# A four-layer model on eight cores: weights fetched at other times, and products in another order, in the second and third layers

### Which function is being tuned?

```python
# second layer, attention (16 differential heads) ...
q, k = _split_qk(x @ Wq.T, b, n) * SCALE, _split_qk(x @ Wk.T, b, n)
att = softmax(einsum('bnqd,bnkd->bnqk', q, k))          # over the heads of one token
diff = att[:, :, :H, :H] - lam * att[:, :, H:, H:]
out = einsum('bnah,bhnd->bnad', diff, v); out = out * rsqrt(mean(out * out) + EPS) * (1.0 - LAM_INIT)
return out.reshape(b, n, DIM) @ Wo.T + bo
# ... cross-attention: the mean over time of a decayed scan of the context, one row for all tokens
summary = mean(einsum('btd,ed->bte', scan(K, kv @ W_in.T + b_in), W_out) + b_out, axis=1)
y = Z + summary; return layernorm(y) * gamma + beta
# ... feed-forward with ternary weights: w -> clip(round(w / mean|w|), -1, 1) * mean|w|, x -> 8 bits
h = silu(bit_linear(x, w_gate)) * bit_linear(x, w_up)
return bit_linear(rms_norm(h, ln_weight), w_down)
# third layer: causal attention with rope ...
q, k, v = split(x @ Wqkv.T + bqkv, 3); att = softmax(where(causal, rope(q) @ rope(k).T * scale, -inf))
return (att @ v) @ Wo.T + bo
# ... latent cross-attention over the context, then
mixed = einsum('btd,rde->bte', x, factors) / sqrt(8) + bias     # 8 factors of 512x512: their sum is used
```

### What was edited?

The first ternary weight (gate) is fetched in the first layer's program, as are two small tensors. The attention's and the summary's steps of the second layer stand in another order on all engines, the two biases enter by products or from other places, gate products for all columns come before those of up, and down's products go by inner halves. In the third layer the fused weight becomes four, two of them loaded at the summary's end; the value product comes after the first turn, the softmax takes its exponentials and sums per head on ScalarE, and heads come out turned. The eight factors are summed by accumulating transfers in two halves.

```diff
@@ first layer, sync
+            sp.dma_start(g.l1_lq, d["l1a_l"]).then_inc(g.l1_small_in, 16)
+            sp.dma_start(g.l1_decay[:, 0:1], d["l1x_decay"]).then_inc(g.l1_small_in, 16)
             load(sp, g, d, "l1x_win", "l1x_wout")
+
+
+            sp.wait_ge(s["step_used"], CHUNKS * len(DVE_STEPS))
+            sp.wait_ge(s["sign_used"], CHUNKS * len(ACT_STEPS))
+            load(sp, g, d, "l1f_gate")
...
@@ l1_attn, tensor
-        keep_clock(pe, g, bank[7])
+        keep_clock(pe, g, bank[7], 6)
...
         rows_matmul(pe, Q, xnT, w[:, :, 0:D]).then_inc(s["proj"], 1)
+        next(summary)
         rows_matmul(pe, K, xnT, w[:, :, D:2 * D]).then_inc(s["proj"], 1)
         next(summary)
         pe.wait_ge(g.l1a_values_in, 16)
         rows_matmul(pe, V, xnT, w[:, :, 2 * D:3 * D]).then_inc(s["proj"], 1)
-        next(summary)
+        ternary.totals(pe, 0)
...
             ins.then_inc(s["scores"], 1)
-        ternary.totals(pe, 0)
-
+        next(summary)
+        next(summary)
...
+            if n == 0:
+                ternary.totals(pe, 1)
         ins.then_inc(s["heads"], 1)
         next(summary)
-        next(summary)
+        pe.wait_ge(s["bo_in"], 16)
+        for n, cols in enumerate(HALVES):
+            pe.matmul(Y[n][0:S, cols], g.ones[0:1, 0:S], bo[:, cols], start=True, stop=False)
         pe.wait_ge(s["o_out"], 1)
         turn_rows(pe, g, o[:].rearrange("p h v -> p (h v)"), TURNED, s["o_turned"], n=P)
-        ternary.totals(pe, 1)
         pe.wait_ge(s["out_in"], 16)
         pe.wait_ge(s["oT"], 1)
-        halves_matmul(pe, Y, oT, wo, s["y"])
+        for n, cols in enumerate(HALVES):
+            rows_matmul(pe, Y[n][0:S, cols], oT, wo[:, :, cols], first=False).then_inc(s["y"], 1)
...
@@ l1_attn, scalar
-        ternary.abs_sums(act, 0, range(0, 6))
+        ternary.abs_sums(act, 0, [1, 2, 3])
+        ternary.abs_sums(act, 1, [0, 1, 2])
         exps(act, 0)
-        ternary.abs_sums(act, 0, range(6, 8))
-        ternary.abs_sums(act, 1, range(0, 2))
+        next(summary)
         exps(act, 1)
-        ternary.rounds(act, 0, range(0, 3))
         next(summary)
-        ternary.rounds(act, 0, range(3, 4))
-        ternary.abs_sums(act, 1, range(2, 4))
-        next(summary)
-        ternary.abs_sums(act, 1, range(4, 8))
+        ternary.abs_sums(act, 1, [3])
+        ternary.rounds(act, 0, range(4))
+        ternary.rounds(act, 1, [0])
...
@@ l1_ffn, vector: after the second half of the 8-bit rows
-            ternary.trims(dve, 2, (2 * n, 2 * n + 1))
+        ternary.trims(dve, 2, [3, 0, 1])
...
@@ l1_ffn, tensor
         for f in range(NF):
-            cols = slice(f * FN, (f + 1) * FN)
-            if f == 2:
-                ternary.totals(pe, 2)
-                pe.wait_ge(tern_sems["means"], 3)
-            rows_matmul(pe, bank[2 * f][0:S, :], qT, tern_gate[:, :, cols])
-            if f == 0:
-                pe.wait_ge(tern_sems["tern"], 2 * PARTS)
-            rows_matmul(pe, bank[2 * f + 1][0:S, :], qT, tern_up[:, :, cols]).then_inc(s["up"], 1)
+            rows_matmul(pe, bank[2 * f][0:S, :], qT, tern_gate[:, :, f * FN:(f + 1) * FN]).then_inc(s["gates"], 1)
+        pe.wait_ge(tern_sems["means"], 3)
+
+        for c in range(DC):
+            pe.wait_ge(tern_sems["tern"], PARTS + c + 1)
+            for f in range(NF):
+                ins = pe.matmul(bank[2 * f + 1][0:S, :], qT[:, c, :], tern_up[:, c, f * FN:(f + 1) * FN], start=c == 0, stop=c == DC - 1)
...
-        for at, cols in enumerate(HALVES):
-            for k, n in enumerate(INNER):
-                chunks = range(n * IC // 2, (n + 1) * IC // 2)
-
-                pe.wait_ge(tern_sems["tern"], (3 * PARTS - 2, 3 * PARTS)[k])
-                pe.wait_ge(s["hT"], k + 1)
+        for k, n in enumerate(INNER):
+            chunks = range(n * IC // 2, (n + 1) * IC // 2)
+            pe.wait_ge(tern_sems["tern"], (3 * PARTS - 2, 3 * PARTS)[k])
+            pe.wait_ge(s["hT"], k + 1)
+            for at, cols in enumerate(HALVES):
...
@@ l1, sync
-                ternary.fetch(sp, 0)
                 ternary.fetch(sp, 1)
...
-                sp.wait_ge(ternary.s["tern"], 3 * ternary.PARTS)
-                load(sp, g, d, "l2a_w", "l2a_wo")
+                sp.wait_ge(summary_sems["spread"], 1)
+                load(sp, g, d, "l2a_wv", "l2a_wo")
+                sp.wait_ge(ternary.s["tern"], 2 * ternary.PARTS)
+                load(sp, g, d, "l2a_wq", "l2a_wk")
...
@@ l2_attn, tensor
-        next(context)
+        turn_qk(0)
+        pe.wait_ge(g.weight_in["l2a_wv"], g.weight_all["l2a_wv"])
+        rows_matmul(pe, bank[3][0:S, :], xnT, w[2]).then_inc(s["proj"], 1)
+        turn_qk(1)
...
-                ins = pe.matmul(HEADS[0:S, cols], eT[:, at, :], v[:, cols], start=True, stop=True)
-        ins.then_inc(s["heads"], 1)
-        pe.wait_ge(s["o_out"], 1)
-        turn_rows(pe, g, o.rearrange("p h e -> p (h e)"), TURNED, s["o_turned"])
+                ins = pe.matmul(HEADS[HD * n:HD * n + HD, k * S:(k + 1) * S], v[:, hd * HD:(hd + 1) * HD], eT[:, at, :],
+                                start=True, stop=True)
...
@@ l2_xattn, gpsimd
-        pool.wait_ge(g.factor_in[0], 16)
+
         for r in range(1, 8):
-            pool.wait_ge(g.factor_in[r], 16)
-            pool.tensor_tensor(g.factor[0][:], g.factor[0][:], g.factor[r][:], ALU.add).then_inc(g.factor_added, 1)
-            pool.wait_ge(g.factor_added, r)
+            for half in range(2):
+                rows = slice(64 * half, 64 * half + 64)
+                if r == 1:
+                    pool.wait_ge(g.factor_in[half], 16)
+                else:
+                    pool.wait_ge(g.factor_added[half], 16 * (r - 1))
+                pool.dma_start(g.factor[rows], d["l2f_factors"][r, rows], accum_op=ALU.add).then_inc(g.factor_added[half], 16)
```

More of the change, by code:

```diff
@@ L1093, in tensor @@
             ins.then_inc(s["scores"], 1)
-        ternary.totals(pe, 0)
+        next(summary)
+        next(summary)
+        pe.matmul(HEADS[:, IN_BLOCK * H:], g.ident[:], dT[:, IN_BLOCK:, :].rearrange("p t h -> p (t h)"), start=True, stop=True)
         pe.wait_ge(s["squares"], 3)
@@ L1098, in tensor, with scalar @@
             pe.wait_ge(s["shares"], n + 1)
-            for t in part if n == 0 else range(part.start, SLOTS):
+            for t in part:
                 for b in range(BLOCKS):
                     ins = pe.matmul(HEADS[block(b), t * H:(t + 1) * H], vT[block(b), t, :], dT[block(b), t, :], start=True, stop=True)
+            if n == 0:
+                ternary.totals(pe, 1)
         ins.then_inc(s["heads"], 1)
         next(summary)
-        next(summary)
+        pe.wait_ge(s["bo_in"], 16)
+        for n, cols in enumerate(HALVES):
+            pe.matmul(Y[n][0:S, cols], g.ones[0:1, 0:S], bo[:, cols], start=True, stop=False)
         pe.wait_ge(s["o_out"], 1)
         turn_rows(pe, g, o[:].rearrange("p h v -> p (h v)"), TURNED, s["o_turned"], n=P)
-        ternary.totals(pe, 1)
         pe.wait_ge(s["out_in"], 16)
         pe.wait_ge(s["oT"], 1)
-        halves_matmul(pe, Y, oT, wo, s["y"])
+        for n, cols in enumerate(HALVES):
+            rows_matmul(pe, Y[n][0:S, cols], oT, wo[:, :, cols], first=False).then_inc(s["y"], 1)
+    def scalar(act, summary, ternary):
         next(summary)
-    def scalar(act, summary, ternary):
+        ternary.abs_sums(act, 0, [0])
         act.wait_ge(s["xn_turned"], 1)
@@ L1241, in scalar @@
         yield
-    return sync, late_sync, vector, tensor, scalar, s
+    return sync, vector, tensor, scalar, s
 def l1_xattn(nc, g, d, ctx, summary_sems):
@@ L1299 @@
     NAMES = ("gate", "up", "down")
[L1300 to L1301 removed]
+    PARTS = 4
+    PW = DC * L1F_I // 4
     def __init__(self, nc, g, d, ctx):
@@ L1397, in l1_ffn @@
     hq = rest[0:S, 2 * D:2 * D + I // 2].bitcast(BF16)
-    gated = [rest[0:S, 2 * D + I // 2 + n * FN:2 * D + I // 2 + (n + 1) * FN] for n in range(2)]
+    gated = [rest[0:S, at:at + FN] for at in (2 * D + I // 2, 2 * D + I // 2 + FN, 0, FN)]
     hT = rest[:, 2 * D + I // 2 + 2 * FN:][:, 0:IC * S // 2].bitcast(BF16).rearrange("p (c t) -> p c t", c=IC)
@@ L1406, in l1_ffn @@
     hm = L.sb("hm", [S, 5 + 2 * NF])
-    s = L.sems("row_scales lnw_in var rstd xn q q_turned qT up gate hidden scaled square mean_sq rms hq h_turned hT y "
+    s = L.sems("row_scales lnw_in var rstd xn q q_turned qT gates ups gate hidden scaled square mean_sq rms hq h_turned hT y "
                "x_done dve_link stats")
@@ L1435, in vector, with hidden, top @@
         dve.wait_ge(s["row_scales"], 1)
-        for f in range(NF):
+        ternary.means(dve, 2)
+        ternary.trims(dve, 1, [1, 2, 3])
+        def hidden(f):
             cols = slice(f * FN, (f + 1) * FN)
             dve.wait_ge(s["gate"], f + 1)
[L1439 to L1442, removed]
-            if f == 0:
-                ternary.means(dve, 2)
+            dve.wait_ge(s["ups"], f + 1)
```

(124 more changed lines are left out.)

191 lines of the change are left out of this document (99 added, 92 removed).

### What does the profiler show before the change?

One profiled execution on the slowest core, in us unless ns is written; L12 is line 12 of the kernel. 1 busy time (PEld: TensorE's weight loads), 2 busy tenths in 40 slices (PEclk: granted clock), 3 DMA queues, 4 the chain that ended last, 5 costly groups with the idle time before them and its releaser, 6 DMA issues. The chain is left out here.

```text
span 571.6 us, 7765 instructions; the slowest of 8 cores (564.8 to 571.6 us)
## 1 busy us (share of the span) xinstructions
PE 464.5 (81%) x2960; PEld 307.0 (54%) x2960; DVE 332.4 (58%) x731; ACT 259.6 (45%) x429; POOL 86.0 (15%) x52
## 2 busy tenths in 40 slices
PE   0899798799998978539716259888999979999885
PEld 0263244344444854338403143676778856978763
DVE  4989999999862654645285833644553046360114
ACT  2728395257866844534945600411577001561110
POOL 0525002530000000002012100002990000000000
PEclk9998789899999997755657677659999999899999
DMA  8761000000400609993000079968596079490000
GB/s 241 253 230 57 1 4 1 1 6 4 147 1 0 205 26 336 336 305 90 0 0 1 1 248 247 300 244 288 186 294 191 1 261 362 145 317 1 1 0 16
DMA packets 13253, 76.44 MB, mean 134 GB/s; under 512 B 4433, under 2 KB 5417, under 8 KB 8192
## 3 DMA queue, kind: packets, MB, share of 16 engines
q1 hardware_dynamic: 12800, 75.83, 41.0%
q10 hardware_dynamic: 416, 0.12, 0.1%
HBM read 75.51 MB, written 0.43 MB: 133 GB/s over the span
## 5 line engine op out<-in xcount | busy, mean ns | idle before, releaser
L822 PE MATMUL psum<-weights,l0f_ident 128*128 128x512 bf16 x225 | 55.6, 397 | 9.8 <-DVE weights L670 9.8
L670 DVE TENSOR_SCALAR weights<-weights 128x1024 bf16<-128x1024 bf16 (+1 forms) x115 | 50.2, 500 | 2.6 <-PE psum L822 2.1
L118 POOL TENSOR_TENSOR row_rstd<-row_rstd,const_mhalf 112x1 f32<-112x1 f32 x12 | 6.6, 548 | 275.8 <-DVE row_rstd L126 275.8
L901 ACT ACTIVATE l0f_signs<-weights,l0f_threshold 128x1024 bf16<-128x1024 bf16 (+1 forms) x45 | 45.6, 1098 | 1.9 <-PE psum L815 1.9
L901 ACT ACTIVATE weights<-weights,l0f_threshold 128x1024 bf16<-128x1024 bf16 x40 | 42.5, 1148 | 3.1 <-POOL weights L615 3.1
L822 PEld LDWEIGHTS psum<-weights,l0f_ident 128*128 128x128 bf16 x225 | 22.6, 101 | 39.6 <-DVE weights L670 13.4
L615 POOL TENSOR_TENSOR weights<-weights,l0f_rscale 128x1024 bf16<-128x1024 bf16 (+1 forms) x16 | 33.9, 2142 | 30.9 <-DVE l0f_rscale L693 30.9
L815 PE MATMUL psum<-l0f_signs,l0f_half_step 128*128 128x512 bf16 x85 | 22.8, 410 | 13.7 <-ACT l0f_signs L901 13.7
L1936 POOL TENSOR_TENSOR weights<-weights 128x2048 f32<-128x2048 f32 x7 | 31.7, 4534 | 11.1 <-DMA weights<-in_l2f_factors 10.7
L610 ACT COPY weights<-psum 128x512 bf16<-128x512 bf16 x33 | 25.7, 855 | 10.2 <-PE psum L599 10.2
L145 DVE TENSOR_TENSOR x_rows<-x_rows,psum 112x256 f32<-112x256 f32 x10 | 4.2, 421 | 44.6 <-PE psum L2017 19.2
(11 more groups left out here) (479 smaller groups left out, 963.2 us busy)
## 6 DMA issues: line engine op xcount, KB each, us to landing
weights<-in_l2f_factors SPq DMA_DIRECT2D x8, 1024.0 KB, 7.7
weights<-in_l1f_gate SPq DMA_DIRECT2D x2, 2048.0 KB, 12.7
weights<-in_l1f_up SPq DMA_DIRECT2D x2, 2048.0 KB, 24.0
weights<-in_l1f_down SPq DMA_DIRECT2D x2, 2048.0 KB, 22.1
weights<-in_l2x_wo SPq DMA_DIRECT2D x1, 4096.0 KB, 30.1
weights<-in_l3a_wo SPq DMA_DIRECT2D x1, 4096.0 KB, 23.3
weights<-in_l0a_w SPq DMA_DIRECT2D x1, 3104.0 KB, 17.4
weights<-in_l2a_w SPq DMA_DIRECT2D x1, 3072.0 KB, 12.8
```

What stands on the lines that cost most here:

```text
L670: dve.tensor_scalar(step[made % SLOTS][:, 0:width_of(q)].rearrange("p (k e) -> p k e", e=BLOCK), raw_blocks[:, blocks_of(q), :], least[k], ...
L822: ins = pe.matmul(code_sum[q % 2][:, c:c + 512], ident16[:], step[made % SLOTS][:, c:c + 512], start=False, stop=last)
L901: act.activation(sign[made % SIGN_SLOTS][:, 0:width_of(q)], raw_blocks[:, blocks_of(q), :].rearrange("p k e -> p (k e)"), ACT.Sign, bias=t ...
```

### How long did it take before?

| | |
|---|---|
| median of 3 runs | 574.66 us (574.25 to 575.76) |
| the profiled execution's own time | 573.36 us |
| its span, slowest core (core 2) | 571.6 us |
| spans of the eight cores | 564.8 to 571.6 us |
| TensorE busy | 464.5 us, 81% |
| VectorE busy | 332.4 us, 58% |
| ScalarE busy | 259.6 us, 45% |
| GpSimd busy | 86.0 us, 15% |
| read from device memory | 75.51 MB |
| mean granted TensorE clock, core 2 | 0.872 |

### Faster or slower?

Run time went down by 4.5%.

The kernel after takes 549.08 us (547.87 to 549.61, 4 runs) against 574.55 us before in the same measurement: a ratio of 0.955 (95% interval 0.953 to 0.957), 25.5 us faster. The prediction was 551 us in a range of 542 to 562 us.

What follows compares the result with a forecast made beforehand. It took the changed stretch as bound by a chain passing between engines, with waits at each step. Terms 11.5 + 4.5 + 9.5 gave 25.5 us, of which 24 were taken off: 551 us, range 542 to 562 us.

Steps and rivals of the forecast that it cites:

- The second layer's attention, given 11.5 us: Second layer, attention: summary products ahead of the heads, up's totals out of the way, summary row spread earlier; 11 to 12 us.
- the wait ahead of the sum: Second layer: spreading the summary row earlier removes the wait of 2.02 us before the cross attention's sum.
- the first term: Second layer's attention: softmax on VectorE hides most of the summary products' 14.8 us; about 1 us returned for delayed heads.
- The second term: Second layer's attention: the up weight's totals no longer stand between turn and output product, about 3 us.
- What denser work would return, 1.5 us: Whole kernel: denser TensorE work or instruction fetching beside transfers may return some, so 24 us taken of 25.5.
- The ternary part, given 4.5 us: Second layer, ternary part: fewer products waiting for down's last piece, and gates ahead of up; 4.5 us together.
- its two terms: Ternary part: 3.5 us from 16 products remaining instead of 24 and an earlier last trim; about 1 us from gates before up.
- The third layer's attention, given 9.5 us: Third layer: no fused-weight wait, earlier scores, no turn of the heads; output product some 6 us closer, 9 to 10 us.
- The serial accumulating transfers, priced at nothing: Third layer: seven dependent transfers add the factors instead of GpSimd; they have slack, so no cost.
- The strongest way to the other side: Third layer: seven accumulating transfers take over 15 us each, not 9; last product waits some 40 us; about 590 us; slower 0.05.

### Why was the prediction right in its total, and where its terms were not?

**The main cause** of the 25.5 us is the second layer, which takes 101.7 us in place of 124.6 us: 16.8 us of the 22.9 lie in its attention, up to the cross-attention's sum, and 6.1 us in the ternary part. In the attention the summary's products no longer stand between the heads and their turn, and the weight transfers no longer lie under the scores and the heads. With the summary's products alone put back behind the heads, the output product comes 7.0 us later; with them moved ahead of the heads in the kernel before and nothing else changed, it comes 5.6 us earlier and the kernel is 5 us faster (ratio 0.991). With the down weight fetched under the scores again, it comes 2.9 us later. The third layer's code alone makes the kernel before 2.9 us slower (ratio 1.005). The new order stands on the early gate fetch: with the gate weight fetched in the second layer again and all else kept, the kernel takes 560.5 us where it otherwise takes 546.8 us on the same chip. That is a wait of 15.5 us which the new order makes of a late weight, less 1.5 us in the first layer, and no measure of the early fetch's share of the gain. The early fetch in the old order was not run, so that share stays open.

**The second layer's attention, given 11.5 us, brings 16.8 us from its start to the cross-attention's sum (74.2 to 57.4), from which the later start takes 1.6 us.** By parts, the turn of the heads comes 8.1 us earlier (57.6 to 49.5), from turn to output product it is 4.4 us less (5.8 to 1.4), and from there to the sum 4.3 us less (10.8 to 6.5). The prediction had given some 6.5 us (a turn that waits 7.5 us behind the ready heads, less 1 us for later heads), 3 us (the totals of the up weight out of the way) and 2 us (the wait ahead of the sum). So the mechanism was partly right, and the size of the first term was not. I let the softmax hide nearly all of the 14.8 us of summary products. Moved alone in the kernel before they push the heads back by 5.8 us and not 1 us, and the turn gains 1.6 us. The second term came about by another way: what stood between turn and output product was ScalarE, whose sums of the up weight had been held up by the same summary products, and the move alone takes 4.0 us out there, with the totals still in their old place.

What made up for the first term was left out of the sum. The projection starts 3.4 us earlier, with fewer clock-keeping products and the small tensors already there. The transfers are gone from under scores and heads (DMA share 1.00 to 0.05), and the gaps of 5.9 and 5.4 us, put down to issue, are 2.4 and 0.5 us. With the summary's products in their old place the heads would be done 33.4 us into the layer and not 42.9; the kernel after spends this on the summary and has them at 42.2.

**What denser work would return, 1.5 us, had the wrong sign in the second layer.** The output product of the attention ran at 0.58 of the full clock before and takes 6.39 us; it runs at 1.00 and takes 3.68 us after. Right ahead of it, but for a few small products and the turn, now stand the eight wide products of the summary's last step, where a stretch of one-column products (granted clock 0.50) and an idle TensorE stood. The first layer did return something: a gap of 2.2 us at 191 us on the slowest core, put down to issue, while the gate weight lands, and a layer that ends 1.6 us later.

The two stretches, before and after (length, busy time of PE, PEld, DVE, ACT, POOL, granted clock, DMA share, GB/s):

```profile
275.40:281.90 6.50, 6.50 (x18) 4.88 (x19) 1.37 (x6) 5.75 (x3) 0.00 (x0) 0.58 0.00 0
```

```profile
265.70:269.50 3.80, 3.68 (x16) 2.75 (x16) 3.11 (x6) 3.80 (x3) 0.00 (x0) 1.00 1.00 362
```

**The ternary part, given 4.5 us, brings 6.1 us** (from the sum to the third layer's start 50.4 to 44.3), and its two terms were off in opposite ways. From the first gate product to the last of up it is 8.8 us in place of 13.7: 4.9 us where about 1 us was given. Waits of 2.4 us for the clipped pieces of up and of 0.7 us for the totals' mean are gone. From there to the turn of the second 8-bit half nothing changes (13.6 and 13.7 us). From that turn to the end of down it is 7.6 us in place of 9.0: 1.4 us where 3.5 us was given to down's products by inner halves. These are stages of the two traces; no run changes one of them alone.

**The third layer's attention, given 9.5 us, brings 12.0 us to its output product (40.0 to 28.0), but this was the step that failed:** the sum ended there. The small latent query weight, in the query weight's old place, is issued behind a 4 MB transfer; TensorE waits 8.8 us for it on the slowest core, and from the output product to the latent queries it is 15.3 us in place of 9.9. The wait costs more than itself. Behind it the granted clock is 0.59 on core 3, and from the latent queries' first product to the next product of the chain it is 3.6 to 3.7 us on all cores, where it was 2.2 us before (at 1.00 on core 2) and is 2.2 us again on six of eight cores with the small weight issued first. All in all the third layer and what follows give 4.7 us.

The serial accumulating transfers, priced at nothing, do cost nothing as the kernel stands, but with little to spare. A half takes 8.2 us at the median from issue to landing, with two halves in flight, and the last is issued 13.3 us ahead of the product that needs it: some 5 us of slack, an estimate from these two numbers. With the small weight ahead of the large one the typical core is 7.4 us faster and the kernel about 1 us, and three cores then wait for the factors, 7.8 us at most. The strongest way to the other side named the right transfers and did not come true, since the seven steps took about 10 us each (on core 3 the first half is issued at 364.98 and the last at 424.81) and not 15.

So the total was met partly by luck: terms that were too small in the second layer (by about 5 us in the attention and 2 us in the ternary part) were balanced by a term in the third that was too large by 5 us and by the later end of the first layer.

### What carries over to other kernels?

A move into an engine's idle time is worth what that idle time is free for: find out first whether the gap is a wait for another engine or one put down to issue while the transfers run at full rate, for the second kind shrank here only when the transfers moved. And look at every engine on which the moved work is waited for: a good part of this move's worth was ScalarE's, which had stood behind the same products. A weight that shares its place with one still in use takes its turn in the queue when it is issued, not when it is listed, so a small one that is needed soon must not stand behind a large one that is needed late. And when an early fetch is the base of a new order, the order pays for its absence in full: here one sum placed ahead of one copy turned a missing 4 MB into 15.5 us.

### What did the runs show of the hardware that was not expected?

TensorE's gaps put down to issue, inside runs of some 220 small products that wait for nothing else, follow the load of the DMA engines: 5.9 and 5.4 us at a share of 1.00, 4.9 us at 0.88, 2.4 and 2.5 us where the transfers had just ended. The instruction queue moved 5 packets and 0.08 MB in the second layer's first 51 us before and as many after. The Trainium skill, "Runtime: NRT & Kernel Launch", section on instruction fetch mechanics, says that each sequencer fetches its instructions in blocks of 16 KiB over a DMA queue of its own, and that this is mostly hidden. The size of the packets agrees (0.08 MB over 5). That the gaps grow with the transfers beside them is shown, by the run that moved down's transfer alone; that they are these fetches, which would then not be hidden here, is argued from size and place and not shown by itself.

Beside 1.00 and 0.50 some cores show a third granted clock for long stretches. Core 7 of the kernel after with the down weight fetched under the scores, two stretches of the third layer (columns as above, the granted clock ahead of the DMA share):

```profile
386.00:392.00 6.00, 6.00 (x30) 4.40 (x29) 1.83 (x4) 2.28 (x5) 1.60 (x2) 0.81 0.81 126
392.00:398.00 6.00, 6.00 (x21) 3.56 (x20) 4.21 (x12) 4.49 (x12) 0.80 (x1) 0.81 1.01 266
```

The Trainium skill, "TensorE: Matmul & The Clock Gate", section "Seeing it yourself", tells of such a state at 13/16 of the full clock, set for a whole die by a limiter of the current once three of its cores run dense products. The value agrees (0.81). Which cores it meets agrees less: in these runs the lower mean clock came and went by pairs of cores (0 and 1, 2 and 3, and so on), one to three pairs at a time. In the unchanged kernel after such pairs have spans of 542 to 571 us, and the rest of the same executions 533 to 547 us. It met this kernel in three of four executions beside the experiments and in none of the four of the first measurement; what sets it off stays open.
